# A state-space layer with a mixture of experts on one core: stores, sums and gathers in another order, and the table of slots summed on TensorE

## The edit

Four things are altered.

1. **Order in the scan.** On SP, `store_xn` and `store_rows` now stand ahead of `store(t - 1)` and `load_res(t)`. On PE the sum of squares is a function of its own, `squares`, after the second `off` half. On DVE `variance(t - 1)` follows `decayed(1)`, and `finish(t - 1)` stands between the two halves of `own`. On POOL `factor(t - 1)` follows the carry product, except in step 15.
2. **The table of slots.** `put`, the DRAM table and its reading back are gone. DVE writes one-hot products (`who`, 32 x 6 x 39 per partition, and `place`, 32 x 128, both bf16) in step 14; PE sums them with 32 matmuls (`tokens`) behind step 14; DVE makes `idx` and `prob` of the sums (`table`) in step 15. Probabilities travel as three bf16 pieces.
3. **Work around it.** `experts_of_tiles` moves from step 14 to step 15, ahead of m's product. Step 14 has no `expert_low` any more; step 15 has expert 0 ahead of `decayed` and experts 1 to 3 at its end (before: 0 and 1 in step 14, 2 to 4 in step 15). ACT loads experts 3 and 4 only after `tokens`, and splits experts 4 to 7 behind the bodies 0 to 3 (before: 5 to 7 behind 1 to 3).
4. **Expert loop on POOL.** `add_rows` stands one gather later.

```diff
@@ sync
                 if t:
                     load_decays2(t)
-                    store(t - 1)
-                    load_res(t)
                 if c == 0 and g + 2 < G:
                     store_xn(g + 2)
                 if c == 0 and g + 1 < G:
                     store_rows(g + 1)
+                if t:
+                    store(t - 1)
+                    load_res(t)
                 if t == T - 3:
                     sp.wait_ge(in_full, NP * (G - 1))
-                    sp.dma_start(lag[:, :], lag_in).then_inc(lag_in_s, 16)
+                    sp.dma_start(tabc[:, :], tab_in.broadcast_to([P, TAB_N])).then_inc(tab_in_s, 16)
@@ gpsimd
-                for n in range(first, last):
-                    pool.indirect_dma_start(tab_d, bass.IndirectOffsetOnAxis(ap=slot_row[:, n:n + 1], axis=0),
-                                            pairs[:, n, :], None).then_inc(tab_put, 16)
...
-                if t:
+                if t == T - 1:
                     factor(t - 1)
...
                 pool.tensor_tensor(carry[:, :, :, :], carry[:, :, :, :], heads(cd, c), ALU.mult).then_inc(cdec, 1)
-                if t == T - 3:
-                    put(10, 14)
+                if t:
+                    factor(t - 1)
...
-            for j in range(J + 1):
+            for j in range(J + 2):
                 if j + 3 < J:
                     gather(j + 3)
-                if j:
-                    add_rows(j - 1)
+                if j >= 2:
+                    add_rows(j - 2)
@@ scalar
-                    act.wait_ge(ctap, 3 * CB * G)
-                    load_expert(act, 3)
...
-                if t == T - 2:
-                    act.wait_ge(yd, 2 * T - 4)
+                if t == T - 1:
+                    act.wait_ge(tok_done, 1)
+                    load_expert(act, 3)
                     load_expert(act, 4)
@@ vector
+                one = who[:, :, 2, :]
+                route.step(dve.tensor_tensor(one, by_tile(hi_f[:, :]),
+                                             tabc[:, TAB["tile"]].unsqueeze(1).broadcast_to([P, 2 * T, J]), ALU.is_equal))
+                route.after()
+                dve.tensor_tensor(who[:, :, 0, :], one, by_tile(tabc[:, TAB["tok_tile"]]), ALU.mult).then_inc(who_done, 1)
+                dve.tensor_scalar(who[:, :, 1, :], one, part[:, 0:1], None, ALU.mult).then_inc(who_done, 1)
+                for n in range(3):
+                    dve.tensor_tensor(who[:, :, 3 + n, :], one, by_tile(pieces[:, n, :]), ALU.mult).then_inc(who_done, 1)
...
+            def table_place(k):
+                dve.wait_ge(in_full, NP * G)
+                dve.tensor_tensor(place[:, k * T:(k + 1) * T, :],
...
-                if t:
-                    variance(t - 1)
                 if more:
                     decayed(0)
-                if t:
-                    finish(t - 1)
...
                 decayed(1)
+                if t:
+                    variance(t - 1)
                 own(0)
                 for n in taken[2:3]:
                     stage(g + 1, n)
+                if t:
+                    finish(t - 1)
@@ tensor
+                for n in range(2 * T):
+                    if n % T == 0:
+                        pe.wait_ge(place_done, n // T + 1)
+                    mm = pe.matmul(given, place[:, n, :], who[:, n, :, :].rearrange("p c j -> p (c j)"),
+                                   start=n == 0, stop=n == 2 * T - 1)
+                mm.then_inc(tok_done, 1)
...
+                if t:
+                    if c == 0 and g + 1 < G:
+                        pe.wait_ge(rows_copied, g + 2)
+                    squares(t - 1)
                 pe.wait_ge(m_done, t + 1)
                 diag(0)
```

More of the change, by code:

```diff
@@ L37, with spans @@
 J = 2 * T + E - 1
-ROW = {}
-for _name, _n in (("rank", E), ("full", T), ("before", E * E), ("tile", J)):
-    ROW[_name] = slice(sum(s.stop - s.start for s in ROW.values()), sum(s.stop - s.start for s in ROW.values()) + _n)
-ROW_N = max(s.stop for s in ROW.values())
+def spans(*parts):
+    at, out = 0, {}
+    for name, n in parts:
+        out[name] = slice(at, at + n)
+        at += n
+    return out, at
+ROW, ROW_N = spans(("rank", E), ("full", T), ("before", E * E))
+TAB, TAB_N = spans(("tile", J), ("lag", J), ("pad", J), ("iota", P), ("tok_tile", 2 * T))
+WHO = 6
 EPS = 1e-5
@@ L205, in block @@
         pf = rs("pf", [1, (J - 3) // 2])
-        lag = rs("lag", [1, J])
+        tabc = rs("tabc", [P, TAB_N])
+        place = Area(nc, left + (second - left) // 2, second)("place", [P, 2 * T, P], BF16)
+        who = Area(nc, raw_at, top)("who", [P, 2 * T, WHO, J], BF16)
         es = Area(nc, left, second)
@@ new lines, in table_place, with table, given @@
+            def table_place(k):
+                dve.wait_ge(in_full, NP * G)
+                dve.tensor_tensor(place[:, k * T:(k + 1) * T, :],
+                                  lo_f[:, k * T:(k + 1) * T].unsqueeze(2).broadcast_to([P, T, P]),
+                                  tabc[:, TAB["iota"]].unsqueeze(1).broadcast_to([P, T, P]), ALU.is_equal
+                                  ).then_inc(place_done, 1)
+            def table():
+                def given(n):
+                    return pi[0][:, :, :].rearrange("p a l -> p (a l)")[:, n * J:(n + 1) * J]
+                rows, pads = w1[:, :, :], w2[:, :, :]
+                rows, pads = (a.rearrange("p t e -> p (t e)")[:, 0:J] for a in (rows, pads))
+                route.step(dve.tensor_scalar(pads, tabc[:, TAB["pad"]], part[:, 0:1], None, ALU.add))
+                dve.wait_ge(tok_done, 1)
+                route.step(dve.tensor_scalar(rows, given(0), float(P), None, ALU.mult))
+                route.step(dve.tensor_copy(prob[:, :], given(3)))
+                route.after()
+                route.step(dve.tensor_tensor(rows, rows, given(1), ALU.add))
+                route.step(dve.scalar_tensor_tensor(out=pads, in0=given(2), scalar=-1.0, in1=pads, op0=ALU.add, op1=ALU.mult))
+                route.step(dve.tensor_tensor(prob[:, :], prob[:, :], given(4), ALU.add))
+                route.after()
+                dve.tensor_tensor(idx[:, :], rows, pads, ALU.subtract).then_inc(idx_done, 1)
+                dve.tensor_tensor(prob[:, :], prob[:, :], given(5), ALU.add).then_inc(prob_done, 1)
@@ L1167, in vector @@
                     spread(g + 2)
+                if t == T - 1:
+                    table()
+                    experts_of_tiles()
                 dve.wait_ge(me, t + 1)
@@ L1174, in vector @@
                 if t == T - 3:
-                    place(0)
-                    place(1)
+                    place_of(0)
+                    place_of(1)
+                elif t == T - 2:
+                    table_row()
+                    table_place(0)
+                elif t == T - 1:
+                    expert_low(dve, 0)
                 if c == 0 and prepares:
@@ L1185, in vector @@
                 if t == T - 3:
-                    place(2)
+                    probabilities()
                 if t == T - 1:
@@ L1207, in vector @@
                 own(1)
-                if t >= T - 2:
-                    if t == T - 2:
-                        experts_of_tiles()
-                    for e in ((0, 1), (2, 3, 4))[c]:
+                if t == T - 1:
+                    for e in range(1, 4):
                         expert_low(dve, e)
@@ L1349, in count_picks, with tokens @@
                 mm.then_inc(pos_done, 1)
+            def tokens():
+                pair_free(G - 1, NP - 1)
+                pair_free(G - 1, NP - 2)
+                pe.wait_ge(who_done, 5)
+                given = pi[0][:, :, :].rearrange("p a l -> p (a l)")[:, 0:WHO * J]
+                for n in range(2 * T):
[4 more added lines that the diff above has]
+                mm.then_inc(tok_done, 1)
             def project(t):
@@ L1361, in project, with squares @@
                 mm.then_inc(op, 1)
+            def squares(t):
                 pe.wait_ge(tree, 3 * t + 3)
@@ L1471, in tensor @@
                 stages(4)
+                if t == T - 2:
+                    tokens()
             pe.sem_inc(gtr, CR)
@@ L1552, in tensor @@
             project(T - 1)
+            squares(T - 1)
             gate_up(0, 0, expert_of(0))
```

113 lines of the change are left out of this document (54 added, 59 removed).

## What the kernel has to compute

```python
xn = _layernorm(x)                                  # x: 2048 tokens x 512
out = x + mamba2(xn) + moe(xn)

def mamba2(u):                                      # 16 heads of 64, state 128, scan along the tokens
    zxbcdt = u @ in_proj_w.T
    ...                                             # causal convolution of 4 taps and silu on xBC
    Y_diag = einsum(C, B, exp(segment sums), x * dt)        # inside a chunk
    states, chunk_decay -> prev                             # carried from chunk to chunk
    Y_off = einsum(C, prev, exp(cumulated sums))
    y = (Y_diag + Y_off + x * D_skip) * silu(z)
    y = y * rsqrt(mean(y * y) + EPS) * norm_w       # the sum of squares of a token
    return y @ out_proj_w.T

def moe(x):                                         # 8 experts of width 192, the 2 best of each token
    probs = softmax(the 2 best scores)
    return sum over the 2 of probs * (silu(x @ gate.T) * (x @ up.T)) @ down.T
```

## The kernel as it stood

| | us |
|---|---|
| median of 3 runs | 827.32 (825.09 to 847.04) |
| the profiled execution | 824.97 |
| its span | 823.1 |
| its mean granted TensorE clock | 0.929 of full speed |

### Profiler output for the unedited kernel

One profiled execution on the slowest core, in us unless ns is written; L12 is line 12 of the kernel. 1 busy time (PEld: TensorE's weight loads), 2 busy tenths in 40 slices (PEclk: granted clock), 3 DMA queues, 4 the chain that ended last, 5 costly groups with the idle time before them and its releaser, 6 DMA issues. The chain is left out here.

```text
span 823.1 us, 12621 instructions
## 1 busy us (share of the span) xinstructions
PE 664.8 (81%) x4157; PEld 537.6 (65%) x4158; DVE 534.3 (65%) x1097; ACT 373.0 (45%) x786; POOL 360.4 (44%) x258
## 2 busy tenths in 40 slices
PE   4774899799799799889979988651767898898892
PEld 3764777678579478667767775530436787777781
DVE  5873979679788788787967986617665533333330
ACT  2637674454653643725546456061215443343331
POOL 1321335335244343433433443886354555555542
PEclk9886999999999999989999999776888999999997
DMA  8524213313123122220330230571154655666553
GB/s 256 193 76 145 91 40 103 104 51 104 53 78 127 54 77 70 97 91 26 103 128 27 78 104 1 185 206 54 56 174 84 106 104 110 104 113 113 104 94 47
DMA packets 32996, 80.91 MB, mean 98 GB/s; under 512 B 5842, under 2 KB 10962, under 8 KB 30770
## 3 DMA queue, kind: packets, MB, share of 16 engines
q1 hardware_dynamic: 21522, 52.75, 19.2%
q0 software_dynamic: 10144, 21.62, 14.5%
q10 hardware_dynamic: 1280, 5.90, 2.3%
HBM read 60.42 MB, written 19.86 MB: 98 GB/s over the span
## 5 line engine op out<-in xcount | busy, mean ns | idle before, releaser
L1335 PE MATMUL pi<-xh,whl 128*128 128x256 f32 x1152 | 172.1, 294 | 4.9 <-DVE zs L906 3.1
L1335 PEld LDWEIGHTS pi<-xh,whl 128*128 128x128 f32 x1152 | 153.4, 197 | 9.2 <-issue 9.1
L900 DVE SCALAR_TENSOR_TENSOR xs<-raw,conv_w,xs 128x256 f32<-128x256 f32 x240 | 116.4, 551 | 14.8 <-ACT xs L625 14.8
L1360 PE MATMUL po<-wo,y 128*128 128x512 f32 x256 | 114.8, 602 | 4.3 <-issue 4.3
L538 POOL DMA_INDIRECT out<-yo,tab x39 | 61.9, 1586 | 80.3 <-ACT yo L768 60.7
L1335 PE MATMUL pi<-xl,whl 128*128 128x256 f32 x576 | 93.8, 286 | 0.0
L1360 PEld LDWEIGHTS po<-wo,y 128*128 128x128 f32 x256 | 48.2, 193 | 59.2 <-issue 59.0
L1335 PEld LDWEIGHTS pi<-xl,whl 128*128 128x128 f32 x576 | 80.8, 194 | 0.0
L647 ACT ACTIVATE m<-m,cs_tok 128x128 f32<-128x128 f32 x256 | 79.4, 388 | 0.5
L628 ACT ACTIVATE zs<-pi 128x512 f32<-128x512 f32 x32 | 19.1, 598 | 112.1 <-PE pi L1335 109.9
L516 POOL TENSOR_TENSOR y<-y,e 128x1024 f32<-128x1024 f32 x15 | 35.8, 2387 | 72.4 <-DVE y L1139 72.4
(11 more groups left out here) (192 smaller groups left out, 1248.6 us busy)
## 6 DMA issues: line engine op xcount, KB each, us to landing
m<-cs_d SPq DMA_DIRECT2D x16, 1024.0 KB, 4.8
e<-cs_d SPq DMA_DIRECT2D x32, 256.0 KB
w_as_read<-in_w_in SPq DMA_DIRECT2D x9, 512.0 KB, 8.7
res<-in_x SPq DMA_DIRECT2D x16, 256.0 KB
out<-o SPq DMA_DIRECT2D x16, 256.0 KB
ew<-in_w_gu ACTq DMA_DIRECT2D x5, 768.0 KB, 5.2
xin<-in_x SPq DMA_DIRECT2D x6, 512.0 KB, 3.4
xn_d<-xin SPq DMA_DIRECT2D x6, 512.0 KB, 3.9
```

The lines of the kernel that those rows point to most:

```text
L900: dve.scalar_tensor_tensor(out=xs[par][:, b, :], in0=raw[:, b, k:k + GT], scalar=conv_w[:, b, k:k + 1], in1=xs[par][:, b, :], op0=ALU.mult ...
L1335: mm = pe.matmul(bank[:, hf, :], whl[:, n, lo, k, hf * P:(hf + 1) * P], xx[:, k, :], start=k3 == 0, stop=k3 == 11)
L1360: mm = pe.matmul(po[:, :], y[:, b, :], wo[:, b, :], start=b == 0, stop=b == XB - 1)
```

## Forecast, written ahead of the run

PE, busy 81% of the span, was taken as the bound through its waits for DVE, POOL and gathers. From 824.97 us, -28 - 6.5 - 14.5 + 5.5 - 16 + 0.5 = -59 gave 766, range 746 to 800.

## Measured

Faster: a run takes 8.7% less time than it did.

The changed kernel takes 754.76 us (median of 9 runs, 752.48 to 758.95) against 827.21 before (10 runs): a ratio of 0.9133, 95% interval 0.9112 to 0.9155, faster. The forecast was 766, range 746 to 800. Both stand in the table, so that one execution's accidents don't pass for effects.

What follows compares the result with a forecast made beforehand.

Steps and rivals of the forecast that it cites:

- A: Even steps 2 to 10: early token stores and moved squares remove waits and slow clock, -28 us (-36 to -13).
- B: Step 13: without scatters POOL's root is ready, so DVE's and PE's waits go, -6.5 us (-8 to -3).
- C: Step 14: one-hot table work replaces expert conversions, PE transposes for step 15 38 us in, -14.5 us (-18.5 to -2.5).
- D: Step 15 to first expert product: DVE gets `table`, `experts_of_tiles` and a conversion ahead, +5.5 us (+2 to +12).
- E: Expert loop: gathers leave about 4 us earlier, 29 intervals at 4.20 us, -16 us (-18.4 to -8).
- The rule weighed: Two-input DVE work blocks against POOL's SBUF reads; second `place` would wait for both y operations, 776 us instead of 766.
- Rival 3: Step 14: one-hots and POOL exclude each other, DVE adding most of POOL's 11 us; 776 us, chance 0.09.
- 1: Even steps: DVE becomes the bound and A halves; 780 us, chance 0.14.
- 2: Expert loop: DMA traffic, not the gather, paces turns, so the interval stays 4.83 us; 782 us, chance 0.10.
- 4: Even steps: e loads ahead in SP's queue keep `store_xn` late, A only -8; 786 us, chance 0.05.
- 6: Step 14: broadcast comparisons cost 15.5 ns an element, 180 us instead of 14.5; 930 us, chance 0.03.
- Rival 5: Whole kernel: nothing new waits, A at -36, E at -18.4, C at -18.5; 748 us, chance 0.07.

Runs made afterwards that it cites:

- s1: Kernel before, with only SP's stores of normalised tokens and decay rows moved ahead of the store of o and load of res: 796.09 us, ratio 0.9608.
- a1: Changed kernel with the old scan order on PE, DVE and POOL, SP's new order kept: 754.46 us, against 758.32 for the changed kernel in the same rounds.
- s3: Kernel before, with only POOL's accumulation in the expert loop one slot later: 807.06 us, ratio 0.9735.
- s2: Kernel before, with the whole scan reordering including the stores, but old table, scatters and expert loop: 803.06 us, ratio 0.9678.
- a2: Changed kernel with DVE's table work of step 14 spread between its other operations: 752.42 us, ratio 0.9092.
- a3: Changed kernel with the first expert's weight conversion in step 15 moved behind the first `decayed`: 754.6 us, ratio 0.9144.
- s4: Changed kernel with the sum of squares put back between projection and first `off` half in step 12 alone: 755.48 us, ratio 0.9120.

## Looking back

### Why the forecast held, and which steps of it did not

The sum was -59, the first profile shows -64.2 (823.1 to 758.9), the medians -72.5: the profile before lay 2.2 us below its median, the one after 6.0 above. That the named waits end was right; several sizes and some causes were not. Part of the nearness is luck: in the first profile the odd steps, step 12 and step 13 came out 6.8 us worse than forecast, the other stages 12.2 better.

**A** came out at -30.7 for the even steps (-28), and the cause that carried it, `store_xn` stuck behind the store of o, is shown by s1. But the step "the squares' wait goes too ... 6.7 in five steps" failed as a gain. The wait went, and came back as a wait for carry: 0.99 us in step 9 of the changed kernel, 0.35 in s1, with odd steps of 31.3 and 30.7 us. I had named the late carry and put 8 us back for it, so the term was right as a sum; its parts say wrongly that two edits gained. One did.

**Step 12**, counted at zero, lost 3.7 us. DVE has no slack ahead of its second `decayed` there, as `choose` keeps it busy; before, the squares cut PE's idling into 0.59 and 1.93 us. Moved away, they leave 2.90 in one piece, and PE goes on at the lower clock: it fell in all six profiles with the squares moved (31.7 to 33.3 us), and in two of the seven with them in the old place (a1 and s3, both 31.1; the others 29.3 to 30.1). So the move lengthens the step, by 0.6 to 4 us; that the one piece is what does it is not shown, as the idling is also longer in total, 2.90 us against some 2.5. I had asked what the move does to the wait for the squares, not to the wait behind it.

**B**: -4.4 and -5.6 against -6.5. The root was ready, as forecast; I had PE waiting 2.4 us for `decayed` (it is 2.54), but not the lower clock behind that wait, and not 1.39 us ahead of the counting of picks. a1 shows that `finish` in its new place is not the cause, which leaves the absent scatters; s2 shows that the reordering alone only hands the wait on to carry.

**C**: -16.3 and -18.4 against -14.5, at the good end of the bounds. `who` was taken at 1.25 ns an element and measured 1.16, but for one of the six, a product with a scalar, at 0.44. The 16 products behind the second `place`, priced at 3 to 4 us, took 3.30, but by luck: they ran at a granted clock of 0.50, the lower level, behind 4.07 us of idling, and in a2 all 32 took 3.43 at full clock. "The expert conversions that left step 14 are the gain's source" names too little. Of the 14.1 us that DVE had ahead of carry, conversions were 5.6 and `experts_of_tiles`, which left too, 8.5; and before that, in step 14, PE had waited for squares whose tree stood behind POOL's scatters:

```profile
548.80 0.59 PE L1363 MATMUL pk<-ones,ysq 128*128 128x1 f32 x2 [7.75 <-POOL ysq L467]
```

That wait is gone in step 14 too, and C does not name it. How the gain divides among these is not shown: no run takes the new table or the moved expert work alone, so the 20 us or so that s1 and s3 leave of the 72.5 are theirs only by difference. What I also did not see is that the place of this work in DVE's queue, not its amount, cost 5 us more (a2).

**D**: +4.8 against +5.5. Of it the conversion ahead of `decayed` is 3.7 us (a3), so `table` and `experts_of_tiles`, which I priced above the conversion, cost about 1.

**E** was undersized: -22.5 with the conversion, against -15.5. The steps that failed are "29 intervals" and "I leave 2.4 for slots where ... an accumulation waits for the one before". The 29 intervals fell to 4.18 us with nothing to leave (-18.8), the seven ahead of them gained another 1.2, the way from the first expert product to slot 2 1.2, and the end of the loop 1.2. s3, with -20.5 us from this edit alone, shows the mechanism and most of the size.

**The rule weighed.** The second `place` was issued at 525.90, while POOL's sum ran from 524.86 to 527.21, and took 3.46 us; alone, in a2, it takes 2.27. POOL's gate, issued at 527.28, took 4.28 instead of 2.35. The Trainium skill (SBUF — State Buffer, "Who interferes with whom") has the later issued of the two block until the first ends; the trace agrees: 1.31 us of `place` lie before POOL's sum ends, and 2.1 of the gate before `place` ends. The 10 us that I drew from it did not follow, for here `place` waits only for the operation already under way, and the next one of POOL waits for `place`. Rival 3 was worth 1.2 us at this place and 1.4 in the three products (5.79 instead of 4.4, from 1.46 each). The row of before that I read the rule from goes another way. Beside its 4.85 us stood not only POOL's sum but also, from 0.26 us after its start, POOL's carry product:

```profile
563.96 1.94 POOL L511 TENSOR_TENSOR carry<-carry,cd 128x1024 f32<-128x1024 f32 x1
```

So that comparison outlasted two operations of POOL, both begun after it; why, and for how many an instruction can wait, stays open.

Of the other rivals, 1 (DVE bounds the even steps) shows only as that 1 us for carry; 2, 4 and 6 fell with s3, s1 and the `who` rows. Rival 5 fell too: new waits did appear, for `decayed` and `place`, and the time is short all the same.

### What to carry to other kernels

A store that waits for a late result holds every store behind it in its queue: the new order of the stores gave 31 us by itself, of the 72 in all, and putting the gathers ahead of the accumulations 20 by itself. When work is added to an engine, put what another engine waits for ahead of it and fill the waits with the rest: the same operations in another order were worth 5 to 7 us in step 14 of this kernel. And a wait that is removed should be followed to the next engine: the squares' came back as carry's, and the wait for POOL's root behind the scatters, in the reordering alone (s2), as a wait for carry a step later.

### What the runs showed of the hardware that was not expected

Whether PE went on at the lower clock after some 2 us of idling in step 12 differed between profiles of the same code there. With 2.90 us in one piece the granted clock fell in all six profiles, over the rest of the step to 0.71 in the changed kernel and to 0.82 in s2; with about 0.6 and 1.9 to 2.0 us and the squares between them it stayed full in five, s1 and s4 among them, and fell to 0.82 in two, a1 and s3. The same program's profiles differ in steps 13 and 14 by 1 to 2 us, so a stage's change of that size needs a second profile. And a `who` product with a scalar, bf16 in and out, took 0.55 us where the products of two tensors took 1.45 over the same 1248 elements.
